# Bursts of zero matmuls ahead of long waits in TensorE's program

**Profiler page.** How to read it: one execution, slowest core, us unless ns; L and a number is a source line. 1 busy time by engine, 2 the same in 40 slices (tenths; PEclk the granted TensorE clock), 3 DMA queues, 4 the chain that set the end, 5 groups by cost and what they waited for, 6 DMA issues and landing times.

```text
span 1055.9 us, 15985 instructions
## 1 busy us (share of the span) xinstructions
PE 894.3 (85%) x4997; PEld 711.7 (67%) x4997; DVE 789.2 (75%) x1629; ACT 607.0 (57%) x1127; POOL 192.8 (18%) x175
## 2 busy tenths in 40 slices
PE   5997989969977788857968999999889999766568
PEld 4996777769943445434547777777589999622447
DVE  4896998758966786664357999999748899589541
ACT  5795788777654443332034888888686878234120
POOL 2001133100023445401020211121000000056400
PEclk9998999989996887667977999999979999789768
DMA  9910332000000000010001111220000000300001
GB/s 198 212 29 1 116 129 99 1 1 2 2 0 1 1 0 0 1 40 1 0 0 46 61 60 60 100 80 12 1 1 2 2 2 2 136 21 0 1 0 40
DMA packets 29399, 38.37 MB, mean 36 GB/s; under 512 B 4672, under 2 KB 25808, under 8 KB 27280
## 3 DMA queue, kind: packets, MB, share of 16 engines
q1 hardware_dynamic: 21024, 29.28, 8.4%
q0 software_dynamic: 8320, 8.39, 4.8%
HBM read 44.87 MB, written 1.18 MB: 44 GB/s over the span
## 4 chain that ended last, share of the span: by engine, by line
PE 66%; DVE 19%; issue 6%; ACT 4%; DMA 3%; POOL 2%; DVEq 0%; SPq 0%; ACTq 0%; POOLq 0%
PE ps L447 22%; PE ps L703 18%; PE ps L1371 4%; DVE h_parts L865 3%; DVE big L875 2%; DMA adjT<-in_adjT 2%; PE ps L1059 2%; DVE big L1251 2%; PE ps L1571 2%; PE ps L309 1%; DVE stats L269 1%; PE ps L422 1%; PE ps L990 1%; PE ps L385 1%; PE ps L670 1%
## 5 line engine op out<-in xcount | busy, mean ns | idle before, releaser
L447 PE MATMUL ps<-G,big 128*128 128x129 f32 x2048 | 239.9, 279 | 5.9 <-DVE big L572 5.8
L447 PEld LDWEIGHTS ps<-G,big 128*128 128x128 f32 x2048 | 236.4, 195 | 7.1 <-DVE big L572 5.2
L572 DVE SCALAR_TENSOR_TENSOR big<-big,F,adjT 128x512 f32<-128x512 f32 x256 | 184.9, 748 | 35.2 <-PE ps L447 13.8
L703 PE MATMUL ps<-hT_parts,w_parts 128*128 128x512 f32 x576 | 165.8, 399 | 8.1 <-POOL w_parts L897 5.6
L508 ACT ACTIVATE big<-ps,KF 128x512 f32<-128x512 f32 x256 | 159.5, 698 | 22.3 <-DVE big L572 18.7
L703 PE MATMUL ps<-h_parts,w_parts 128*128 128x512 f32 x576 | 163.9, 394 | 6.2 <-DVE h_parts L865 6.2
L865 DVE TENSOR_TENSOR h_parts<-big,h_parts 128x512 fp32r<-128x512 f32 x192 | 150.0, 782 | 1.1
L875 DVE TENSOR_TENSOR big<-big 128x512 f32<-128x512 f32 x192 | 138.0, 722 | 13.3 <-ACT big L790 10.7
L790 ACT ACTIVATE big<-ps,b_T 128x512 f32<-128x512 f32 x192 | 131.2, 687 | 19.1 <-PE ps L703 17.6
L783 ACT CAST h_parts<-big 128x512 fp32r<-128x512 f32 x192 | 118.3, 616 | 34.3 <-DVE big L875 34.0
L703 PEld LDWEIGHTS ps<-hT_parts,w_parts 128*128 128x128 f32 x576 | 110.2, 193 | 35.4 <-issue 6.6
(11 more groups left out here) (296 smaller groups left out, 1209.4 us busy)
## 6 DMA issues: line engine op xcount, KB each, us to landing
big<-comb_L SPq DMA_DIRECT2D x14, 1024.0 KB, 4.8
adjT<-in_adjT POOLq DMA_DIRECT2D x8, 1024.0 KB, 31.3
expert_in<-in_L_ffn_W SPq DMA_DIRECT2D x16, 256.0 KB, 5.1
adjT<-in_L_hyinT SPq DMA_DIRECT2D x1, 2336.0 KB, 10.3
expert_in<-in_L_ffn_W SPq DMA_DIRECT2D x16, 128.0 KB, 4.1
x<-in_x SPq DMA_DIRECT2D x4, 256.0 KB, 4.1
adjT<-in_L_hyoutT SPq DMA_DIRECT2D x1, 1024.0 KB, 6.6
out<-x SPq DMA_DIRECT2D x4, 256.0 KB, 2.3
```

The source lines that it names most:

```text
L447: mm = pe.matmul(ps[:, b0 + i // 2, i % 2 * VC:(i % 2 + 1) * VC], PR[:, j % SLOTS, i * P:(i + 1) * P], G[:, sign, j, :], start=(j == 0 and ...
L572: dve.scalar_tensor_tensor(PR[:, j % SLOTS, :], scaled[:, j % AHEAD, :], F[:, sign, j:j + 1], adjT[:, j, c * 512:(c + 1) * 512], ALU.min i ...
L703: mm = pe.matmul(out, w[p], xs[q], start=flags["first"] and step == 0, stop=flags["first"] and step == 2, skip_group_check=not flags["first"])
```

**Starting point.**

| what | value |
| --- | --- |
| median of 3 runs | 1058.81 us (1057.44 to 1059.81) |
| the profiled execution | 1057.77 us |
| its span, first to last instruction | 1055.9 us |
| mean granted TensorE clock | 0.893 |
| TensorE busy (PE) | 894.3 us, 85% |
| VectorE busy (DVE) | 789.2 us, 75% |
| ScalarE busy (ACT) | 607.0 us, 57% |
| GpSimd busy (POOL) | 192.8 us, 18% |
| chain that ended last | PE 66%, DVE 19%, issue 6%, ACT 4%, DMA 3%, POOL 2% |

**Reference program.**

```python
h = layernorm(x)                      # computed anew before each of the layers below
x = x + elu(gat(h, adj, W0, a0))      # gnn0: softmax over j with adj_ij > 0 of leaky_relu(s1_i + s2_j), times h @ W0
x = x + moe(h, 8 experts, H=256)      # moe0: sum over the top 2 experts of gelu(h @ W1 + b1) @ W2 + b2
x = x + gat(h, adj, W1, a1)           # gnn1: the same without elu
x = x + mamba2(h)                     # mamba: chunks of 128 rows, conv of 4 taps, scan over chunk states
x = x + sage(h, adj)                  # sage: concat(adj @ h / degree, h) @ weight + bias
x = x + moe(h, 8 experts, H=512)      # moe2: relu, weighted by the softmax of the top 2 gates
x = x + elu(gat_signed(h, adj, W3, a3))  # gnn3: softmax of the scores and of their negatives, both times h
x = x + slice_attention_hydra(h)      # slice: softmax into 64 slices, a two-way state-space mixer over
                                      # the slices, and back to the rows
```

**Modification.** A helper `warm(pe, bank, count)` issues `count` matmuls of the zero tile (128x128 zeros against 128x256 bf16 zeros) into one PSUM bank that the next real work overwrites. It is called at eleven places, which makes 22 bursts and 510 zero matmuls in one execution: the first norm group of gnn1 and gnn3 (28 each), the scores (8, three times), the first segment (12, three times), the last norm group of the next stage (30, 30 and 40), ahead of the experts' mixing weights (20 and 40), in mamba ahead of the carry (26) and at each of four `front` calls (24), and in the slice stage (38, 18, 22 and 34). In gat_tensor a wait for the last `hT` group comes before the burst of 8, and in `front` the wait for `m_cb_masked` moves ahead of the turns. No real matmul is changed, added or removed.

```diff
--- before.py
+++ after.py
@@ -300,6 +300,12 @@
                 act.activation(norm_row(n, i), x[:, i, :], ACT.Identity, bias=shift[:, i:i + 1],
                                scale=rstd[:, i:i + 1]).then_inc(S("h_rows_act"), 1)
 
+        def warm(pe, bank, count):
+
+            pe.wait_ge(S("zeros"), 1)
+            for _ in range(count):
+                pe.matmul(ps[:, bank, 0:256], zeros[:, 0:P], zeros[:, 0:256], start=True, stop=True)
+
         def norm_tensor(pe, n, c, bank):
             for i in range(4 * c, 4 * c + 4):
                 if i < 4 * c + 2:
@@ -399,11 +405,15 @@
             for c in range(NG):
                 if c >= 2:
                     pe.wait_ge(S("hT"), NG * n + c - 1)
+                if c == 0 and L != "L0":
+                    warm(pe, 0, 28)
                 norm_tensor(pe, n, c, c % 2)
                 if c:
                     values(c - 1)
             values(NG - 1)
 
+            pe.wait_ge(S("hT"), NG * n + NG)
+            warm(pe, 0, 8)
             pe.wait_ge(S("scores"), NG * (l + 1))
             pe.transpose(ps[0:NT, 0, 0:P], scores[:, 1, :], ident[:, :]).then_inc(S("scores_turned"), 1)
             pe.wait_ge(S("extremes"), l + 1 if L != "L3" else 4)
@@ -426,6 +436,7 @@
 
             segments = gat_segments(L)
             spread_rise(*segments[0])
+            warm(pe, 0, 12)
             for k, c, sign in segments:
                 if k - SEG0[L] < 2:
                     if L == "L3":
@@ -451,6 +462,7 @@
             if L == "L0":
                 gates(pe, 0, n + 1, NG - 2, 4 + NG % 2)
                 pe.wait_ge(S("gate_sums"), NG - 2)
+            warm(pe, 4 + (NG - 1) % 2, 40 if L == "L3" else 30)
             norm_tensor(pe, n + 1, NG - 1, 4 + (NG - 1) % 2)
             if L == "L0":
                 gates(pe, 0, n + 1, NG - 1, 4 + (NG - 1) % 2)
@@ -722,6 +734,7 @@
             pe.wait_ge(S("hT_lo"), NG * (m + 1))
             for i in range(LAG):
                 up(0, items[i])
+            warm(pe, 3, 40 if m else 20)
             pe.wait_ge(S("comb"), m + 1)
 
             pe.transpose(ps[:, 3, 0:P], comb[:, :, :].rearrange("p e i -> p (e i)"), ident[:, :])\
@@ -1007,11 +1020,12 @@
 
             def front(g):
 
+                if g is not FIRST:
+                    pe.wait_ge(S("m_cb_masked"), g + 1)
+                warm(pe, 6, 24)
                 turn(g, 0)
                 turn(g, 1)
                 pe.wait_ge(S("m_conv"), g * 4 + (4 + 4))
-                if g is not FIRST:
-                    pe.wait_ge(S("m_cb_masked"), g + 1)
                 for i in range(4):
                     mm = pe.matmul(ps[:, 6, i * P:(i + 1) * P], conv_out[0:NS, 2, i * P:(i + 1) * P],
                                    conv_out[0:NS, 3, i * P:(i + 1) * P], start=True, stop=True)
@@ -1028,6 +1042,7 @@
             pe.matmul(ps[:, 4, 0:64], tri[:, :], dts[:, 4, :], start=True, stop=True)
             pe.matmul(ps[:, 4, 64:128], ones[:, :], dts[:, 4, :], start=True, stop=True).then_inc(S("m_cum"), 1)
             segsum(0, 0)
+            warm(pe, 6, 26)
             pe.wait_ge(S("m_carry"), 1)
             segsum(0, 1)
             front(FIRST)
@@ -1507,12 +1522,14 @@
             slice_groups(pe, body)
             pe.wait_ge(S("s_acc"), NT + 2)
             pe.matmul(ps[:, 5, :], ones[:, :], s_acc, start=True, stop=True).then_inc(S("s_norm"), 1)
+            warm(pe, 6, 38)
             pe.wait_ge(S("s_AT"), later("s_AT", 1))
             for k in range(4):
                 mm = pe.matmul(ps[:, 6, k * P:(k + 1) * P], wfx_T[:, k * P:(k + 1) * P], A_T[:, k * P:(k + 1) * P],
                                start=True, stop=True)
             mm.then_inc(S("s_st"), 1)
 
+            warm(pe, 1, 18)
             pe.wait_ge(S("s_stT"), later("s_stT", 8))
             pe.wait_ge(S("s_swT"), NT + 2)
             for k in range(4):
@@ -1542,12 +1559,14 @@
             for k in range(4):
                 mm = pe.transpose(ps[0:SG, 6, k * P:(k + 1) * P], hc[:, k, :], ident[:, :])
             mm.then_inc(S("y_turned"), 1)
+            warm(pe, 7, 22)
             pe.wait_ge(S("y_mix"), after_mamba("y_mix", 2))
             pe.wait_ge(S("y_rows"), after_mamba("y_rows", 1))
             for h in range(SH):
                 mm = pe.matmul(ps[0:SG, 7, h * SG:(h + 1) * SG], hy_mix[:, h * SG:(h + 1) * SG],
                                hx_rows[:, h * SG:(h + 1) * SG], start=True, stop=True)
             mm.then_inc(S("y_y"), 1)
+            warm(pe, 1, 34)
             pe.wait_ge(S("y_normed"), after_mamba("y_normed", 1))
             for k in range(4):
                 mm = pe.transpose(ps[:, 1, k * SG:(k + 1) * SG], hy_a[:, k * P:(k + 1) * P], ident[0:SG, 0:SG])
```

**Outcome.** Change in run time: -2.7%.

The changed kernel takes 1029.5 us (median of 4 runs, 1025.96 to 1034.87) against 1059.1 us before: a ratio of 0.9728, with a 95% interval of 0.9684 to 0.9772. The profiled execution took 1025.96 us, its span was 1024.1 us (before 1055.9 us) and its mean granted clock 0.950 (before 0.893).

| stage | before | after | change |
| --- | --- | --- | --- |
| gnn0 and gates, to the first expert product | 100.5 | 97.3 | -3.2 |
| experts of moe0, to the update of x | 109.8 | 113.3 | +3.5 |
| gnn1 and the norm of mamba | 89.0 | 87.1 | -1.9 |
| mamba | 180.2 | 160.1 | -20.1 |
| sage and gates, to the first expert product | 79.4 | 80.2 | +0.8 |

The account below looks back on a forecast made before the run. The prediction took TensorE at its lower clock as the bound where the change acts. Gains of 23 us in mamba, 16 us in the slice stage and 10 us elsewhere, 49 us less a third, gave 1026 us, range 1008 to 1045 us.

Parts of the forecast that it names:

- What bounds the kernel there: Where the change acts: TensorE at its lower clock, VectorE busy about half or less, each stretch behind an idle wait.
- Mamba, 23 us: In mamba: four groups shrink by busy time times clock, about 4.7 x 3 + 9.3 = 23 us.
- The price of a zero matmul: All bursts: 0.115 us each from bf16 matmul columns, 58 us for 510, twice that at the lower clock.
- The fear that the bursts begin at the lower clock: Front bursts of 24 in mamba: 5.5 us instead of 2.8 us where the clock is low, possibly ending after the wait.
- The slice stage, 7.1, about 5 and 4.0 us: Two stretches in the slice stage and one ahead of it shrink at the higher clock, together 16 us.
- Elsewhere, about 10 us: Gates, mixing weights and attention starts: an estimated gain of 10 us.
- The third taken off, 16 us: Whole kernel: a third off the gross 49 us for bursts outlasting waits and work then waiting on VectorE; 33 us remain.
- The way to the other side: All bursts: clock stays low, waits outlasted by 1 us on average, costing 22 us, 1081 us; chance of slower 0.08.

**Why the prediction was right, and where it was off.**

The main cause of the gain: zero matmuls in the place of idle waits keep TensorE at its higher clock, so that the real work behind the waits takes less time. The time at the lower clock fell from 226 to 102 us and the kernel from 1059.1 to 1029.5 us. With the waits of the change but no zero matmul the kernel took 1058.1 us, with every burst cut to a quarter 1056.0 us. So neither the order of the waits nor the mere presence of a burst is the cause.

The forecast was 1026 us in a range of 1008 to 1045 us, and 1029.5 us was measured. It summed 23 us for mamba, 16 us for the slice stage and 10 us elsewhere, and took a third off.

**What bounds the kernel there.** The forecast said TensorE, at its lower clock. It held: in mamba VectorE had 125.4 us of work in 180.2 us before and 127.1 us in 160.1 us after. It now comes closer to being the bound itself. The forecast also put each slow stretch behind a wait for the norm or for the convolution. That fits mamba and the weights of the logits; in the tail of the slice stage the waits were others, of 4.9, 2.6, 3.1 and 4.5 us for short work of VectorE.

**Mamba, 23 us: right in three of four groups.** The forecast took 4.7 us for each of three groups of chunks and 9.3 us for the fourth. Each group begins with its turns, behind the wait for the convolution. These are the turns before:

```profile
326.98 0.69 PE L998 MATMUL ps<-ident,expert_in 128*128 128x128 f32 x2 [4.10 <-DVE expert_in L1264]
...
361.52 0.44 PE L998 MATMUL ps<-ident,expert_in 128*128 128x128 f32 x2 [3.22 <-DVE expert_in L1264]
...
396.84 0.44 PE L998 MATMUL ps<-ident,expert_in 128*128 128x128 f32 x2 [3.22 <-DVE expert_in L1264]
...
432.44 0.69 PE L998 MATMUL ps<-ident,expert_in 128*128 128x128 f32 x2 [3.23 <-DVE expert_in L1264]
```

and after, where the bursts stand ahead of them:

```profile
324.84 0.44 PE L1011 MATMUL ps<-ident,expert_in 128*128 128x128 f32 x2 [2.42 <-DVE expert_in L1279]
...
358.58 0.44 PE L1011 MATMUL ps<-ident,expert_in 128*128 128x128 f32 x2 [0.60 <-DVE expert_in L1279]
...
388.96 0.44 PE L1011 MATMUL ps<-ident,expert_in 128*128 128x128 f32 x2 [0.60 <-DVE expert_in L1279]
...
419.33 0.44 PE L1011 MATMUL ps<-ident,expert_in 128*128 128x128 f32 x2 [0.60 <-DVE expert_in L1279]
```

From turn to turn the second and the third group gave 4.9 and 5.2 us, and the fourth, up to the turns of the next norm (at 471.92 and 450.21 us), 8.6 us. The first gave only 0.8 us (34.5 to 33.7 us): behind its burst TensorE still waited 2.42 us, and the clock fell again. With 20 zero matmuls more in that burst the wait was 0.25 us and the group took 30.1 us, 4.5 us less than before. The stage as a whole gave 20.1 us. TensorE's real work in it fell by 23.1 us, from 137.5 us to 128.6 us less 14.2 us for 122 zero matmuls; this counts the whole stage and not the forecast's stretches, so that it equals the forecast is chance. With mamba's bursts alone the kernel took 1041.4 us, 16.7 us less than before.

**The price of a zero matmul.** The forecast said 0.115 us, from the columns of the bf16 matmuls; 0.116 us was measured. (Their row is labelled as at clock 1.00; over them, from 493.3 to 537.4 us, it was 0.96.) The fear that the bursts begin at the lower clock, at twice the price, did not come true in the changed kernel: the longest took 283 ns from start to end, the median 273 ns. At the lower clock one takes 421 ns, as some did when every burst was cut to a quarter or doubled.

**The slice stage, 7.1, about 5 and 4.0 us: the mis-sized term.** It took a clock of 1.00 for granted behind each burst. The weights of the logits gave 3.3 of 4.0 us, but the tail gave 5.2 us where 12.1 us were forecast: 3.1 us up to the first product at 1012.27 us before and 981.58 us after, where 7.1 us were forecast, 1.0 us in its last products (10.8 to 9.8 us), where it was about 5, and 1.0 us between them. That "about 5" is 6.1 us by the forecast's own row (12.66 x 0.48), and the row reaches 3.5 us beyond the tail, into the mixing back, which took 0.9 us longer than before. The clock of the tail was 0.80. The clock fell again twice inside it, in the view by stretch of the changed kernel:

```profile
968.70:982.00 13.30, 13.30 (x67) 9.06 (x68) 6.52 (x28) 4.76 (x11) 0.00 (x0) 0.74 0.00 0
993.90:1003.80 9.90, 8.20 (x40) 7.72 (x40) 0.85 (x3) 0.58 (x1) 0.00 (x0) 0.56 0.00 0
```

**Elsewhere, about 10 us: an estimate worked out from no row.** The stages in question gave 3.2 (gnn0 and gates), 1.9 (gnn1) and 4.1 us (gnn3), 9.2 us in all. But the experts of moe0 took 3.5 us longer, 113.3 instead of 109.8 us, a term that the forecast did not have. The stage took 113.0 us in the kernel without mamba's bursts, and 109.1 to 110.0 us in the kernels in which gnn0 and moe0 had no zero matmuls or a quarter of them. The first 2.0 us are the burst of 20 itself. It stands where TensorE had no wait: before, the mixing weights followed the expert products without idle time. Before:

```profile
105.20 3.73 PE L735 MATMUL ps<-ident,comb 128*128 128x128 f32 x32
```

After:

```profile
101.72 2.36 PE L307 MATMUL ps<-zeros 128*128 128x256 bf16 x20
...
104.02 3.74 PE L748 MATMUL ps<-ident,comb 128*128 128x128 f32 x32
```

So of the head start of 3.2 us at the first expert product 1.2 us were left at the mixing weights. A later wait for weights took these. TensorE's instructions there after the change:

```profile
149.10 0.84 PE L715 MATMUL ps<-h_parts,w_parts 128*128 128x512 f32 x3
153.67 1.64 PE L715 MATMUL ps<-hT_parts,w_parts 128*128 128x512 f32 x3 [3.73 <-POOL w_parts L910]
155.12 1.48 PE L715 MATMUL ps<-h_parts,w_parts 128*128 128x512 f32 x3
```

and before:

```profile
150.52 0.84 PE L703 MATMUL ps<-h_parts,w_parts 128*128 128x512 f32 x3
153.73 0.95 PE L703 MATMUL ps<-hT_parts,w_parts 128*128 128x512 f32 x3 [2.37 <-POOL w_parts L897]
154.52 0.86 PE L703 MATMUL ps<-h_parts,w_parts 128*128 128x512 f32 x3
```

GpSimd, which itself had waited for the weights from memory, had them ready at the same moment in both (153.7 us), so TensorE, which came 1.4 us earlier, waited 3.73 us instead of 2.37 us. Behind the longer wait four groups of three products ran at the lower clock (1.64 and 1.48 us instead of 0.95 and 0.86 us). That hardly counts in the end: from 153.7 us on the stage took 0.3 us longer than before. The burst of 40 at the same place in moe2 cost about as much as it gave: TensorE had waited 2.27 us there before, and from the first expert product to the first behind the mixing weights it took 13.9 us instead of 13.3 us. No run left these two bursts out alone.

**The third taken off, 16 us, with the reason that bursts end after their waits.** The size was nearly right (gross 49 us, measured 29.6 us), the reason mostly wrong. Only 8.3 us of bursts are on the chain that ended last, 6.6 us of them the two ahead of the mixing weights. By the spans of the stages the shortfall is 17 us: 3 us in mamba, about 9 us in the slice stage, where the clock fell again, and about 6 us elsewhere, most of it the 3.5 us of moe0. That the deduction comes to about the same is chance. The cost itself is real when the bursts are long: at twice the length the kernel took 1058.5 us, all of the gain lost, at a clock of 0.956.

**The way to the other side** was that the bursts run at the lower clock and outlast their waits by 1 us on average. The first half was ruled out by the 283 ns; the second half is what doubling the bursts did.

The Trainium skill, TensorE: Matmul & The Clock Gate, section "Part 1: The HAM clock gate", says that the lower clock is the default state and that recent activity of the engine releases it. The runs agree: 0.893 without bursts, 0.950 with them. The same page, section "Loop structure matters more than you think", says that long waits between matmuls make them run at the lower clock. In the changed kernel it fell behind a wait of 2.42 us in mamba and stayed up when that wait was cut to 0.25 us.

**What to carry to other kernels.**

Where an engine's clock falls in its waits, look at the stretches behind the waits: busy time times granted clock tells what the real work would take at the higher level. In three groups of mamba that came out within 0.7 us (4.9, 5.2 and 8.6 us for 4.7, 4.7 and 9.3 us); it holds only where the clock then stays up. Fill such a wait with work that nobody needs, sized from the idle time that the profile shows and a little short of it: bursts of 24 (2.8 us) that left 0.60 us of a wait paid, the one that left 2.42 us hardly did, a quarter of every burst gave at most 4.6 us in all, and twice as many zero matmuls took everything back. Put none where the engine does not wait: 20 of them cost 2.0 us there. Then look at the trace again for waits that the faster work has made longer, and for places where the clock still falls.

**What the runs showed of the hardware that was not expected.**

The clock fell in a stretch in which the profile shows TensorE without any idle time: 13.30 of 13.30 us busy at 0.74, from 968.7 us in the tail of the slice stage. With bursts of twice the length ahead the whole tail ran at 1.00. What brought the clock down there is open; no run varied the products.

The length of one wait does not tell whether the clock falls behind it. Before the change TensorE waited twice for about as long in the experts of moe0. Behind the 2.37 us that end at 153.73 us its groups of three products stayed at 0.84 to 0.95 us. Behind these 2.39 us they soon took longer:

```profile
178.38 0.95 PE L703 MATMUL ps<-hT_parts,w_parts 128*128 128x512 f32 x3 [2.39 <-POOL w_parts L897]
...
180.28 1.48 PE L703 MATMUL ps<-hT_parts,w_parts 128*128 128x512 f32 x3
```

In the loop of the slice stage TensorE waited for GpSimd 15 times, 22.0 us in all. The longest wait, of 3.50 us, was followed by the lower clock (2.08 us for two products); behind one of 2.03 us the same two took 1.13 us:

```profile
930.88 2.08 PE L1497 MATMUL ps<-big 128*128 128x512 f32 x2 [3.50 <-POOL big L1643]
...
938.86 1.13 PE L1497 MATMUL ps<-big 128*128 128x512 f32 x2 [2.03 <-POOL big L1643]
```

From 936 to 984 us, with 13 waits of at most 2.29 us, TensorE was busy for only 30.26 of 48 us and the clock stayed at 1.00:

```profile
936.00:984.00 48.00, 30.26 (x101) 13.23 (x101) 42.28 (x69) 18.85 (x48) 31.40 (x26) 1.00 0.00 0
```

The same program gets another clock in each execution: 0.950, 0.944, 0.950 and 0.937 in the four runs of the changed kernel, with 1025.96, 1032.44, 1026.63 and 1034.87 us in the same order. The Trainium skill, TensorE: Matmul & The Clock Gate, section "Part 1: The HAM clock gate", says that how many matmuls run at the lower clock varies from run to run; the four mean clocks differ, which fits.
